# Mixer block turn: column-grouped sums of squares with a copied and transposed block, separate banks for the output products, decay scans after the convolution taps

## What was changed

- Sums of squares: GpSimd's addition of the two halves (`add_squares`) is dropped. TensorE sums both halves in bank 5: 8 matmuls with 32 columns of ones as weights and 128 columns of squares moving, one chunk of tokens to each group of 32 rows of the bank. ScalarE copies the 128x128 result to SBUF (`keep_sums`), TensorE transposes it (`turn_sums`) between the transposes of x and the output products, and VectorE reads one column of each group.
- Output products: the first output tile of a block uses bank 6 in place of bank 7, which the fourth uses too; the waits go with it, and the products inside the chunks wait for the addition of the first output tile.
- VectorE order: the third scan and the first `decay_b` go from ahead of `finish_y` to behind the taps and `split_y_lo`; `mean_square` goes ahead of `weigh` and the fourth scan.
- GpSimd: `decay_c` of the next block waits until the block's three chunk states are made.

```diff
-        half_banks, out_banks_of = (banks[2], banks[3]), (banks[7], banks[0], banks[1], banks[7])
+        half_banks, out_banks_of = (banks[2], banks[3]), (banks[6], banks[0], banks[1], banks[7])
...
             if not b.first:
                 pe.wait_ge(v_ready, b.count(1))
+                pe.wait_ge(out_added, b.plus(-1).count(QT, 1))
...
         def sum_squares(pe, b):
-            pe.wait_ge(sq_added, b.count(1, 1))
-            for i in range(QT):
-                last = nc.tensor.matmul(banks[5][:, i:i + 1], z_c[:, b.par, 0, i * P:(i + 1) * P], ones[:, 0:1], start=True, stop=True)
-            last.then_inc(sq_done, 1)
+            pe.wait_ge(sq_ready, b.count(1, 1))
+            for j in range(CT):
+                for c in range(QT):
+                    last = nc.tensor.matmul(banks[5][c * NS:(c + 1) * NS, 0:P], ones[:, 0:NS], z_c[:, b.par, j, c * P:(c + 1) * P],
+                                            start=(j == 0), stop=(j == CT - 1), skip_group_check=True)
+            last.then_inc(sq_summed, 1)
+
+        def turn_sums(pe, b):
+            pe.wait_ge(sums_kept, b.count(1, 1))
+            nc.tensor.transpose(banks[5][:, P:2 * P], z_c[:, b.par, 0, 0:P], ident[:]).then_inc(sq_done, 1)
...
             sum_squares(pe, b)
             if not b.last:
                 turn_x(pe, nx)
+            turn_sums(pe, b)
             for i in range(QT):
                 out_tile(pe, b, i)
...
+        def keep_sums(act, b):
+            act.wait_ge(sq_summed, b.count(1, 1))
+            act.sem_inc(waited, 1)
+            nc.scalar.copy(z_c[:, b.par, 0, 0:P], banks[5][:, 0:P]).then_inc(sums_kept, 1)
...
+            keep_sums(act, b)                  (scalar_block, ahead of tokens_x of the next block)
...
             if not b.last:
                 scan_decay(dve, nx, 1)
-                scan_decay(dve, nx, 2)
-                decay_b(dve, nx, 0)
             finish_y(dve, b)
...
             split_y_lo(dve, b)
             if not b.last:
+                decay_b(dve, nx, 0)
+                scan_decay(dve, nx, 2)
+            mean_square(dve, b)
+            if not b.last:
+                weigh(dve, nx, 0)
                 scan_decay(dve, nx, 3)
-                weigh(dve, nx, 0)
-            mean_square(dve, b)
...
-        def add_squares(pool, b):
-            assert CT == 2
-            pool.wait_ge(sq_ready, b.count(1, 1))
-            pool.sem_inc(waited, 1)
-            nc.gpsimd.tensor_tensor(z_c[:, b.par, 0, :], z_c[:, b.par, 0, :], z_c[:, b.par, 1, :], ALU.add).then_inc(sq_added, 1)
...
         def pool_block(pool, b):
             if not b.last:
+                pool.wait_ge(state_ready, b.count(QT - 1, QT - 1))
                 decay_c(pool, b.plus(1))
-            add_squares(pool, b)
             root(pool, b)
```

More of the change, by code:

```diff
@@ L360, in build @@
             sem("state_ready"), sem("carried"))
-        y_done, u_ready, y_ready, y_hi_made, y_split, sq_ready, sq_added, sq_done = (
-            sem("y_done"), sem("u_ready"), sem("y_ready"), sem("y_hi_made"), sem("y_split"), sem("sq_ready"), sem("sq_added"), sem("sq_done"))
+        y_done, u_ready, y_ready, y_hi_made, y_split, sq_ready, sq_summed, sums_kept, sq_done = (
+            sem("y_done"), sem("u_ready"), sem("y_ready"), sem("y_hi_made"), sem("y_split"), sem("sq_ready"), sem("sq_summed"), sem("sums_kept"), sem("sq_done"))
         v_ready, rs_ready, out_done, out_added = (
@@ L1172, in out_tile @@
                 pe.wait_ge(y_split, b.count(1, 1))
[L1173 to L1177, removed]
+            elif b.last:
+                if i > 1:
+                    pe.wait_ge(out_added, b.count(QT, i - 2))
+            elif i < QT - 1:
                 pe.wait_ge(in_taken, b.plus(1).count(IN_TILES, ZA + i))
+            elif not b.first:
+                pe.wait_ge(out_added, b.count(QT))
             for j in range(CT):
@@ L1348, in scalar_block @@
                 split_w_hi(act, next_weights(b), XB)
+            keep_sums(act, b)
             if not b.last:
@@ L1427, in mean_square @@
             dve.sem_inc(waited, 1)
-            nc.vector.tensor_scalar(v_grp[:], banks[5][:, 0:QT], 1.0 / GC, EPS, ALU.mult, ALU.add).then_inc(v_ready, 1)
+            nc.vector.tensor_scalar(v_grp[:], banks[5][:, P:2 * P].rearrange("p (c r) -> p c r", c=QT)[:, :, 0], 1.0 / GC, EPS, ALU.mult, ALU.add).then_inc(v_ready, 1)
         def chunk_state(dve, b, c):
@@ L1600, in build @@
         end = At(NG - 1, NQ - 1)
-        end_banks = (banks[7], banks[6], banks[4], banks[7])
+        end_banks = (banks[6], banks[4], banks[7], banks[6])
         def head_turn(pe, t):
@@ L1633, in last_tensor @@
             sum_squares(pe, end)
-            for i in range(1, QT):
+            out_tile(pe, end, 1)
+            turn_sums(pe, end)
+            for i in range(2, QT):
                 out_tile(pe, end, i)
@@ L1667, in last_scalar @@
             take_y(act, end)
+            keep_sums(act, end)
             for t in range(HEAD):
@@ L1739, in last_pool @@
             head_rstd(pool, 1, 0, QT)
-            add_squares(pool, end)
             root(pool, end)
```

## What the kernel has to compute

```python
zxbcdt = (hidden_states @ W_in + b_in) * mup_vector     # z, xBC, dt
xBC = silu(causal_conv(xBC, 4 taps) + conv_b)            # x, B, C
dt = softplus(dt + dt_bias)
a = exp(dt * -exp(A_log))
db = dt[..., None, None] * x[..., None] * Bh[:, :, :, None, :]
states = associative_scan(combine, (a, db), axis=1)[1]   # s_t = a_t s_(t-1) + db_t
y = einsum('blhps,blhs->blhp', states, Ch) + D_param[None, None, :, None] * x
y = y.reshape(Bb, Ll, D_SSM) * silu(z)
yg = y.reshape(Bb, Ll, G, D_SSM // G)                    # 8 groups of 256 channels
var = mean(yg * yg, axis=-1, keepdims=True)
y = (yg * rsqrt(var + EPS)).reshape(Bb, Ll, D_SSM) * norm_w
return y @ W_out + b_out
```

## The kernel as it stood

| what | value |
| --- | --- |
| median of the runs | 1406.9 us |
| profiled execution, its own time | 1400.0 us |
| its span | 1398.3 us |
| mean granted TensorE clock, share of full speed | 0.919 |
| TensorE matmuls (PE) busy | 1168.8 us, 84% |
| VectorE (DVE) busy | 1029.1 us, 74% |
| ScalarE (ACT) busy | 539.4 us, 39% |
| GpSimd (POOL) busy | 330.0 us, 24% |
| share of the chain that ended last: PE, DVE | 38%, 26% |

### Its profile

How to read it: one execution, slowest core, us unless ns; L and a number is a source line. 1 busy time by engine, 2 the same in 40 slices (tenths; PEclk the granted TensorE clock), 3 DMA queues, 4 the chain that set the end, 5 groups by cost and what they waited for, 6 DMA issues and landing times.

```text
span 1398.3 us, 26066 instructions
## 1 busy us (share of the span) xinstructions
PE 1168.8 (84%) x7619; PEld 961.4 (69%) x7620; DVE 1029.1 (74%) x1608; ACT 539.4 (39%) x1212; POOL 330.0 (24%) x316
## 2 busy tenths in 40 slices
PE   5758994089678999999999999999999998489980
PEld 5646783067457778777777777777777778468870
DVE  6652433997678898989899889989898995523336
ACT  2501110056745454545545454545454444111110
POOL 1034562160001111111111111111111121246640
PEclk9999997589889999999999999999999997589995
DMA  9469545415483242532533433425234314944439
GB/s 358 186 249 411 174 164 200 133 32 173 144 213 106 77 117 77 126 82 71 122 105 70 108 104 81 104 77 131 79 77 114 100 61 181 413 146 164 165 128 360
DMA packets 111937, 209.17 MB, mean 150 GB/s; under 512 B 13710, under 2 KB 40954, under 8 KB 107542
## 3 DMA queue, kind: packets, MB, share of 16 engines
q1 hardware_dynamic: 96832, 150.86, 35.9%
q0 software_dynamic: 14784, 57.68, 11.7%
q10 hardware_dynamic: 278, 0.10, 0.0%
HBM read 145.67 MB, written 62.91 MB: 149 GB/s over the span
## 4 chain that ended last, share of the span: by engine, by line
PE 38%; DVE 26%; issue 9%; DMA 3%; ACT 2%; DVEq 1%; POOL 1%; SPq 1%; ACTq 0%; POOLq 0%
PE bank L1181 10%; DVE x_c L1377 10%; PE bank L538 8%; PE bank L1096 5%; PE bank L1122 3%; DVE x_c L1460 3%; PE bank L1108 2%; PE bank L1059 2%; PE bank L1152 2%; DVE xres L775 2%; DVE wts L1399 1%; PE bank L1622 1%; PE bank L527 1%; DVE wts L1422 1%; DVE xres L1451 1%
## 5 line engine op out<-in xcount | busy, mean ns | idle before, releaser
L1096 PE MATMUL bank<-xn_hi,w_hi 128*128 128x512 f32 x512 | 207.7, 406 | 12.8 <-DVE w_lo L1359 12.8
L1096 PE MATMUL bank<-xn_lo,w_hi 128*128 128x512 f32 x512 | 200.9, 392 | 0.0
L1096 PE MATMUL bank<-xn_hi,w_lo 128*128 128x512 f32 x512 | 200.9, 392 | 0.0
L753 DVE TENSOR_TENSOR mix_y_sb<-bank,mix_eb 128x512 f32<-128x512 f32 x78 | 53.9, 692 | 170.9 <-issue 99.1
L1181 PE MATMUL bank<-wo_hi,y_both 128*128 128x512 f32 x512 | 176.7, 417 | 1.4 <-DVE y_both L1373 1.4
L1377 DVE SCALAR_TENSOR_TENSOR x_c<-x_raw,par,x_c 128x512 f32<-128x512 f32 x192 | 167.9, 888 | 10.6
L1399 DVE TENSOR_TENSOR_SCAN wts<-a_flat,ident 128x512 f32<-128x512 f32 x128 | 152.4, 1211 | 3.8 <-DMA a_flat<-a_rows 3.8
L589 ACT CAST mix_xg_T_hi<-bank 128x512 fp32r<-128x512 f32 x78 | 45.8, 587 | 264.6 <-PE bank L527 264.6
L1515 POOL TENSOR_TENSOR z_c<-z_c 128x512 f32<-128x512 f32 x32 | 48.7, 1521 | 419.7 <-ACT z_c L1319 419.7
L1096 PEld LDWEIGHTS bank<-xn_hi,w_hi 128*128 128x128 f32 x512 | 96.9, 189 | 38.1 <-DVE w_lo L1359 13.3
L1451 DVE SCALAR_TENSOR_TENSOR xres<-bank,rs_grp,xres 128x512 f32<-128x512 f32 x128 | 90.9, 745 | 41.5 <-PE bank L1181 20.8
(11 more groups left out here) (259 smaller groups left out, 2282.3 us busy)
## 6 DMA issues: line engine op xcount, KB each, us to landing
a_flat<-a_rows SPq DMA_DIRECT2D x128, 256.0 KB, 3.7
w_raw<-in_L_attn_W_in_dram SPq DMA_DIRECT2D x36, 256.0 KB, 3.5
mix_w_raw<-in_L_ffn_expert_w_dram SPq DMA_DIRECT2D x8, 1024.0 KB, 11.7
xn_rows<-mix_xn SPq DMA_DIRECT2D x8, 1024.0 KB, 6.7
w_parts_hi<-mix_w_hi SPq DMA_DIRECT2D x8, 1024.0 KB, 19.4
w_parts_lo<-mix_w_lo SPq DMA_DIRECT2D x8, 1024.0 KB, 21.8
mix_w_raw<-pair_rows SPq DMA_DIRECT2D x8, 1024.0 KB, 13.0
g_rows<-g_stage SPq DMA_DIRECT2D x16, 512.0 KB, 3.0
```

The lines of the kernel that those rows point to most:

```text
L753: nc.vector.tensor_tensor(m.y_sb[:, u, :], out_banks[u][:], m.eb[:, ds(e * (D // UNIT), D)], ALU.add).then_inc(m.y_ready, 1)
L1096: last = nc.tensor.matmul(banks[i % 2][:], w_grp[pw][:, i, k, :], xn[px][:, k, b.tb * BLK:(b.tb + 1) * BLK], start=(k == 0 and n == 0), st ...
```

## Forecast, written ahead of the run

The prediction took the mixer loop through VectorE and a nearly full TensorE as the bound, TensorE capping the gain: most of 1.0 us idle and 0.5 us of sums saved, 0.3 us added, about 31 us over 32 blocks: 1376 us (1362 to 1395).

## On the chip

The kernel now needs 3.3% less time.

The changed kernel takes 1358.4 us (median of 4 runs, 1353.8 to 1359.1), the kernel before beside it 1405.8 us (4 runs). The ratio is 0.9674, with a 95% interval of 0.9642 to 0.9707: 41 to 50 us less. The profiled span went from 1398.3 to 1356.7 us, 41.6 us less.

A forecast was written before the change was run, and what follows sets the result against it.

The forecast's parts named there:

- The taps: VectorE's convolution taps: without GpSimd's addition beside them, the 1.66 us tap shortens, returning about 0.9 us a block.
- The scan and decay step: VectorE ahead of the gating: moving 1.2 and 0.4 us away returns most of 1.6 us where VectorE comes late.
- slower case: Mixer blocks: sums' round trip and GpSimd's decay multiplication beside a scan add 0.5 us each, about 1423 us; chance 0.06.
- capped by TensorE: Mixer block: nearly full TensorE limits the gain to about 1.0 us a block, about 31 us over 32 blocks.
- most of 1.0 us of waiting: TensorE before transposes and sums: most of its 1.0 us idle time a block, nearly all waiting for Silu, goes.
- 0.5 us off the sums: TensorE's sums of squares: 1.05 us a block falls to about 0.5 us with 16 instructions in four column groups.
- 0.3 us for the added transpose: TensorE, transposing the copied sums: adds up to 0.3 us a block.
- The banks: Output products on TensorE: the new banks change little, since no output product waits there now.

## Review

### Why the prediction was right about the way and missed the size

**The main cause.** VectorE's in-order stream sets the length of a mixer block, and the change frees it in two ways. The first: GpSimd's addition of the squares no longer runs beside the convolution taps. One tap of six had taken 1.66 us instead of 0.76; the mean tap fell from 898 to 750 ns. With a GpSimd addition of the same size put back, its result used by nobody, the mean tap was 896 ns again and the ratio to the kernel before rose from 0.967 to 0.987: 1.9 of the 3.3 per cent. The second: a scan and a weighing now stand where VectorE waited for the root and the output products, and a scan and a decay step no longer stand ahead of the gating. With the new order alone those waits fell from 23.0 to 1.2 us in 420 us, and the ratio was 0.982. Sums and banks alone gave 0.977, and with the new order, without GpSimd's new wait, 0.966. The gains nearly add up: 0.6 per cent is missing, and the intervals, 0.4 to 0.5 per cent either way on each ratio, do not tell that from nothing. In the profiles a block of the loop took 24.02 us before, 23.04 with sums and banks alone, 23.19 with the order alone and 22.44 with both, so neither way is clearly the larger.

**The taps: right.** The prediction gave the taps' return as about 0.9 us a block. VectorE's tap time fell from 5.24 to 4.42 us a block, and the stretch from first tap to transposes by 0.75 us. The Trainium skill, "SBUF — State Buffer", section "Who interferes with whom", says that a VectorE instruction with two SBUF inputs contends with a GpSimd instruction that reads SBUF, and one with at most one SBUF input, outside VectorE's two-port modes, does not. The traces agree: taps, scans, decay steps and weight splits grew beside GpSimd (a decay step 0.77 instead of 0.4 us), while an output addition, one of whose inputs lies in PSUM, kept its 0.75 us.

**The scan and decay step: right in kind, half of it given back.** The prediction expected most of 1.6 us where VectorE came late to the gating, and that the moved work would vanish in waits behind the taps. The waits did take it. But the gating came only 0.32 us sooner after the products across chunks (1.37 to 1.05 us); with the new order alone it came 0.62 us sooner. The wait that makes GpSimd's decay multiplication start behind the chunk states put it where VectorE runs a scan and splits weights: a split of the output weights took 1262 ns instead of 749, and 748 with that wait taken out of the changed kernel. With VectorE's old order and this wait, two scans took 3.36 instead of 2.33 us and the ratio was 0.9925; without the wait it was 0.9771. In the new order it costs too little to be told apart in the times (0.9674 against 0.9657); in the profiled loops it cost 0.24 us a block. The prediction had this collision only in its slower case.

**The step that failed: the gain "capped by TensorE" at about 1.0 us a block.** The prediction took TensorE for nearly full and added up what it would save: most of 1.0 us of waiting and 0.5 us off the sums, less 0.3 us for the added transpose. The block lost 1.34 us. Against that sum, TensorE's idle time before sums and transposes fell by 0.64 us and the sums by 0.42 us, a little less than forecast. Two terms were mis-sized the other way: transposes with the added one grew by only 0.07 us, and the output products shrank by 0.36 us, a term that the sum did not have. The granted clock after the waits for Silu had been 0.69 on average in one stretch of the kernel before; over the loop it rose from 0.97 to 1.00. That term is not a gain of its own, however: transposes of a constant that filled the wait in the kernel before shortened the output products by 0.30 us a block and left the time where it was (ratio 1.0023), since VectorE then came 0.30 us later to the gating.

And the cap stood too low. TensorE had no idle time at all in 11 of the changed kernel's 31 blocks, and ten of these took 22.09 us each (one has its state products at 794.30 and 816.39 us); the kernel before had no such block, and its blocks took 24.02 us, not the 23.3 us that counting instructions in a cut window gave. There was room for 1.9 us, and 1.3 of it was used. VectorE was 0.57 us less busy and 0.59 us less idle a block (from its groups over 29 blocks, which lost 1.30 us each; the two add up to less, as instructions that follow each other overlap a little in the records). TensorE's ledger was summed where VectorE's should have been.

**The banks.** The prediction gave them little. The groups of the kernel before show 1.4 us of idle time ahead of the output products in the whole span, all of it for y and none for a bank. With VectorE's new order and the old banks the output products waited 1.6 us for an output addition in 420 us, 0.09 us a block. The banks were not changed alone, so their share of the 0.977 of sums and banks is argued, not shown.

**The size in us.** The two profiled spans differ by 41.6 us, 31 blocks by 41.5 us, the medians by 47.4 us. With 1.0 us a block the prediction had 31 us.

### What to carry to other kernels

When two engines are both almost full, sum the stream of the one that the other waits for, stage by stage round the loop, before calling the other a cap; a block that never waited shows where the cap is. A GpSimd instruction can hold a VectorE instruction with two SBUF inputs up for a good part of its length (0.8 to 0.9 us for additions of 1.3 to 1.7 us here): place it beside instructions that read PSUM, or give the work to an engine with idle time. Work that must follow a reduction's round trip goes behind work that needs none of it, so that the wait for the root is filled.

### What the runs showed of the hardware that was not expected

The collision goes both ways: GpSimd's root over 128x4 values took 1095 ns on average in the kernel before and 2255 ns in the changed one, where the timeline has it beside a weighing with both inputs in SBUF (GpSimd from 809.79 for 1.82 us, VectorE from 809.53 for 1.22 us). In twelve of its 19 runs between 640 and 1060 us it took 1.8 to 2.0 us and hid behind VectorE's work. In the other seven it took 2.89 us, and an output addition waited 0.92 us for it each time, 6.4 us together. Why these seven were longer stays open; with the decay multiplication's new wait taken out the mean was 1896 ns and no output addition waited. And 16 sum instructions of 128 columns in four column groups took 0.64 us a block, against 0.5 us estimated from 32 in two column groups (1.97 us).
